# A decoder block on one core: the three order tables of the batch loop redrawn

## The diff under test

The three tables are drawn up anew. They hold the same tasks as before; SP's and POOL's instructions and the tables of the first batches, the end and the tail stay. With `PE_TASKS` the turn of the two `y_ps` banks changes too. In the functions `router` and `z1`, the wait for the reads of X3 is handed to `fill`, which leaves out those that the wait for the bank already covers. Of the tables a few lines stand here; from L1100 on, lines of the changed kernel have numbers one lower.

```diff
--- before.py
+++ after.py
@@ -56,56 +56,56 @@
 PE_TASKS = (
-    (26, "M", 14, 0), (26, "H", 1, 0), (26, "M", 15, 0), (26, "S", 0, 0), (26, "S", 0, 1), (26, "S", 1, 0),
-    (26, "S", 1, 1), (28, "S", 2, 0), (28, "S", 2, 1), (28, "H", 2, 0), (30, "M", 16, 0), (30, "PV", 6, 0),
...
+    (26, "M", 14, 0), (26, "H", 1, 0), (26, "M", 15, 0), (26, "H", 2, 0), (26, "S", 0, 0), (26, "S", 0, 1),
...
+    (62, "PJ", 0, 3), (62, "Z1", 1, 0))
 ACT_TASKS = (
...
+    (12, "QK", 3), (12, "GT", 0), (16, "ON", 0), (16, "SC", 0), (16, "ON", 1), (20, "AT", 0), (22, "G", 1),
...
 DVE_TASKS = (
...
-    (60, "EN", 0), (62, "M", 31), (62, "LN1A", 2), (62, "LN1A", 3))
...
+    (32, "M", 16), (32, "SU", 3), (32, "C", 5), (32, "O", 0), (32, "TN", 2), (34, "M", 17), (34, "SU", 4),
+    (38, "SU", 6), (40, "M", 20), (40, "O", 1), (42, "M", 21), (42, "LN3S", 0), (42, "SU", 7), (44, "M", 22),
...
+    (56, "M", 28), (56, "LN1A", 3), (58, "M", 29), (60, "M", 30), (62, "M", 31), (62, "EN", 0))
@@ -1097,11 +1097,12 @@
 
             def router(g, t):
                 y = y_of(g, "PJ", 0)
-                if t == 0 or t == 2 and is_last(g):
-                    for k in range(KT):
-                        taken(pe, g, "X3", t + k)
+                turned = [("X3", t + k) for k in range(KT)]
                 if t == 0:
-                    fill(pe, g, "PJ", 0)
+                    fill(pe, g, "PJ", 0, after=turned)
+                elif t == 2 and is_last(g):
+                    for u in turned:
+                        taken(pe, g, *u)
                 tok = slice(P * t, P * t + P)
                 both, one = y[:, 2 * E * t:2 * E * t + 2 * E], y[:, 2 * E * t:2 * E * t + E]
                 mm(both, xt_hi[:, 0, tok], proj_c[:, 0].rearrange("p a e -> p (a e)"), True, False)
@@ -1112,9 +1113,7 @@
                     last.then_inc(y_full, 1)
 
             def z1(g, n):
-                for j in range(KT):
-                    taken(pe, g, "X3", j + (KT * n if is_last(g) else 0))
-                y = fill(pe, g, "Z1", n)
+                y = fill(pe, g, "Z1", n, after=[("X3", j + (KT * n if is_last(g) else 0)) for j in range(KT)])
                 tok = slice(D * n, D * n + D)
                 mm3(y[:, 0:D], [(win1_hi[:, k, :], win1_lo[:, k, :], xt_hi[:, k, tok], xt_lo[:, k, tok])
                                 for k in range(KT)]).then_inc(y_full, 1)
```

## The program it belongs to

```python
x = x + attention(layernorm(x), Wq, bq, Wk, bk, Wv, bv, Wo)             # 16 heads of 16
x = x + cross_attention(layernorm(x) * gamma + beta, context, ...)      # 16 heads of 64, 64 context rows
x = x + ffn(layernorm(x), proj, C1, Win1, Wout1, C2, Win2, Wout2)

# attention: scores[q=0, k=-1] and scores[q=-1, k=0] are set to -1e9 before the softmax
# ffn, per token:
a = entmax15(layernorm(x @ proj))                       # router over 16 experts
h = gelu((concat(x, 1) @ Win1 * (a @ C1)) @ Wout1.T)    # rank 128, 1024 wide
y = (concat(h, 1) @ Win2 * (a @ C2)) @ Wout2.T
```

## Where the time went without the edit

| | |
|---|---|
| time, median of 3 runs | 1092.02 us (1083.95 to 1093.68) |
| time of the profiled execution | 1085.39 us |
| its span, first to last instruction | 1083.6 us |
| PE busy | 1000.3 us (92%) |
| DVE busy | 766.6 us (71%) |
| ACT busy | 619.3 us (57%), 62 table loads of 1283 ns in it |
| POOL busy | 149.2 us (14%) |
| mean granted clock of PE | 0.981 |
| chain that ended last | PE 66%, DVE 18%, issue 6%, ACT 4%, SP's queue 3% |

### Profiler output for the unedited kernel

One profiled execution on the slowest core, in us unless ns is written; L12 is line 12 of the kernel. 1 busy time (PEld: TensorE's weight loads), 2 busy tenths in 40 slices (PEclk: granted clock), 3 DMA queues, 4 the chain that ended last, 5 costly groups with the idle time before them and its releaser, 6 DMA issues.

```text
span 1083.6 us, 16347 instructions
## 1 busy us (share of the span) xinstructions
PE 1000.3 (92%) x5310; PEld 573.8 (53%) x5310; DVE 766.6 (71%) x1575; ACT 619.3 (57%) x848; POOL 149.2 (14%) x174
## 2 busy tenths in 40 slices
PE   5889998999989999899999998999889998998997
PEld 4434433546545745465555645474546544555764
DVE  3557554788788768876797669876897688637762
ACT  2345664654546666566647665666666656654532
POOL 2000000022011300121012200230012102111321
PEclk9899998999989999999999999999999999999999
DMA  6588675543230042111511051114211140021001
GB/s 159 149 238 255 187 222 164 170 146 108 55 113 12 21 155 61 50 31 31 183 52 29 12 180 44 35 25 140 75 49 30 30 166 21 1 107 50 1 1 39
DMA packets 91288, 97.41 MB, mean 90 GB/s; under 512 B 10547, under 2 KB 76790, under 8 KB 89174
## 3 DMA queue, kind: packets, MB, share of 16 engines
q1 hardware_dynamic: 91222, 96.63, 30.1%
HBM read 41.34 MB, written 29.36 MB: 65 GB/s over the span
## 4 chain that ended last, share of the span: by engine, by line
PE 66%; DVE 18%; issue 6%; ACT 4%; SPq 3%; DMA 1%; POOL 1%; DVEq 0%; ACTq 0%
PE y_ps L913 22%; PE x_ps L913 16%; PE pv_ps L913 8%; PE sm_ps L913 7%; PE st_ps L913 7%; DVE mx L1527 6%; PE y_ps L1073 3%; SPq L774 2%; PE y_ps L1040 1%; DVE stat L1547 1%; ACT probs L1336 1%; DMA pt<-in_L_xattn_w_out 1%; DVE x1t_lo L1517 1%; ACT xt_hi L1336 1%; DVE xt_lo L1517 1%
## 5 line engine op out<-in xcount | busy, mean ns | idle before, releaser
L1527 DVE TENSOR_REDUCE mx<-sm_ps 128x2 f32<-128x1024 f32 x256 | 312.7, 1221 | 123.6 <-PE sm_ps L913 118.4
L1336 ACT ACTIVATE probs<-st_ps 128x1024 f32<-128x1024 f32 x256 | 261.7, 1022 | 157.9 <-PE st_ps L913 141.6
L913 PE MATMUL pv_ps<-probs,v_all 128*32 128x512 f32 x1024 | 137.8, 616 | 0.4 <-ACT o_t L1336 0.4
L913 PE MATMUL sm_ps<-k_st,q_st 50*128 50x512 f32 x512 | 121.9, 471 | 12.7 <-DVE mx L1527 5.2
L913 PE MATMUL st_ps<-q_st,k_st 52*128 52x512 f32 x512 | 120.9, 467 | 6.6 <-ACT probs L1336 6.1
L913 PE MATMUL x_ps<-b_cat,pt 128*128 128x256 f32 x448 | 114.7, 388 | 0.3 <-ACT pt L1336 0.2
L913 PEld LDWEIGHTS sm_ps<-k_st,q_st 50*128 50x128 f32 x512 | 48.7, 186 | 108.0 <-DVE mx L1527 47.4
L913 PEld LDWEIGHTS st_ps<-q_st,k_st 52*128 52x128 f32 x512 | 48.6, 185 | 88.4 <-issue 44.4
L913 PEld LDWEIGHTS x_ps<-b_cat,pt 128*128 128x128 f32 x448 | 79.9, 189 | 23.2 <-issue 8.7
L913 PE MATMUL y_ps<-a_cat,xt_hi 128*128 128x512 f32 x240 | 83.6, 430 | 5.7 <-DVE xt_lo L1517 4.9
L677 POOL TENSOR_TENSOR px<-px,cst 128x512 f32<-128x512 f32 x56 | 58.0, 1043 | 197.1 <-DVE cst L1622 197.1
(11 more groups left out here) (300 smaller groups left out, 1696.2 us busy)
## 6 DMA issues: line engine op xcount, KB each, us to landing
a_scr<-a_cat SPq DMA_DIRECT2D x32, 512.0 KB, 5.1
a_cat<-a_scr SPq DMA_DIRECT2D x8, 2048.0 KB, 8.1
q_st<-qk_hi SPq DMA_DIRECT2D x128, 64.0 KB, 2.3
k_st<-qk_hi SPq DMA_DIRECT2D x128, 64.0 KB, 2.3
b_scr<-b_cat SPq DMA_DIRECT2D x8, 1024.0 KB, 5.2
b_cat<-b_scr SPq DMA_DIRECT2D x8, 1024.0 KB, 9.7
xa<-in_x SPq DMA_DIRECT2D x9, 512.0 KB, 3.7
q_st<-qk_lo SPq DMA_DIRECT2D x64, 64.0 KB, 2.3
```

The costliest lines, as they stand in the source:

```text
L913: return nc.tensor.matmul(dst, lhs, rhs, start=start, stop=stop, **kw)
L1336: return nc.scalar.activation(dst, src, f, **kw)
L1527: nc.vector.tensor_reduce(mx[:, c % 2, :].rearrange("p (m x) -> p m x", m=2)[:, :, col], sm_ps[:], axis=AX, op=ALU.max).then_inc(sm_taken, 1)
```

## Timing with the edit

Run time went down by 0.59%.

The changed kernel takes 1082.05 us (median of 20 runs, 1077.59 to 1090.12), the kernel before 1091.34 us over 20 runs. The ratio on record is 0.9941, with a 95% interval of 0.9921 to 0.9961: 0.6% less, some 6.4 us, clear of noise, and inside the 1% that was called no change. The two medians alone would make it 9.3 us, the two means 8.0; the record does not say how the ratio is formed. The forecast was 0.3% less.

What follows compares the result with a forecast made beforehand. DVE's chain bounds a pass up to the first cross score, PE the rest. Terms -0.8 - 0.95 - 0.3 + 0.5 + 0.45 + 0.4 = -0.7 us a pass, -3.5 in five: 1092.0 to 1088.5 us, range 1074 to 1102.

Steps and rivals of the forecast that it cites:

- H2 into the wait, -0.8: H2's three matmuls move into PE's 0.85 us wait ahead of the first cross score: -0.8 us a pass, at worst 0.
- First part, -0.95: DVE's chain up to the first cross score loses idle time: -0.95 us a pass, between -2.3 and +0.65.
- its first step: At the loop's turn, with EN0 last, M0 starts 2.5 us behind P0 instead of 3.48: 1.0 us won.
- The other two steps: DVE's waits ahead of M10 and M14 close, 1.3 us won; new DVE idle time in four places costs 1.35 us.
- LN2's factor as a cap: POOL makes LN2's factor behind `xo`, so a variance over 1.5 us sooner would only wait for `xo`.
- the -0.3: Second part: new spacing of P and M removes two waits of some 0.15 us, at M22 and M24.
- M21's +0.5: Second part: M21 waits for M20's reduce, now behind M19, two SU and LN1's mean: +0.5 us (0 to 1.2).
- +0.45 for the first Z1: Second part: the first Z1 comes sooner behind the copies of X3 and waits: +0.45 us (0 to 0.9).
- +0.4 for the table loads: Exponentials behind paired table loads with a gelu between, at P44, the next P0 and S4's bank: +0.4 us (0 to 1.5).
- GT0 at 0: The gelu pad ahead of P14's exponential makes P16 late by 0.1 us, hidden beside DVE's backlog: 0 (0 to 0.65).
- The slower rival, GT0: P16 is late by 1.5 us, the first part loses 1.5 us, +2.4 a pass in all: 1104 us; chance 0.17.
- the faster rival: Second-part costs don't arise, -2.05 us a pass, and PE's clock gives some back: about 1078.5 us; chance 0.31.

## Looking back

### Why the prediction was right, and where it was not

The sign, the size and the range held: 0.6% less against 0.3%, 1082 us in a range of 1074 to 1102. The mechanism was right in part only, and that the number came out is partly luck: the passes gave some 2 us where 3.5 were summed, and the clock, which the forecast left out, gave the larger part. By its own words, two of the three signs of being wrong came: the first part of the turned passes stayed over 49 us, and the clock moves the time more than the order does. The third did not: P16 waits 0.2 us.

- **H2 into the wait, -0.8:** right. The cross score follows H2 at once, and alone in the old order the move gives 0.6 us a pass.
- **First part, -0.95:** its first step failed. "M0 would start at -0.8 + 0.1 + 1.8 + 1.4 = 2.5 us behind P0" took the 1.41 us of issue as a fixed length that follows the last instruction, in all five passes. The stretch is some 3.4 us from the start of the last instruction that waits, it stands in the three turned passes alone, and before the change M31 and LN1's applications covered 2 us of it. With EN0's chain last, 3.3 us lie bare. So M0 came 0.8 us later instead of 1.0 sooner in the three turned passes, at 4.3 us behind P0. In the second pass it came at 1.1, which is the sum without its 1.4, and 0.9 us sooner than the 2.0 of the old order there. The other two steps nearly cancelled, as summed (-1.3 and +1.35): with the old end of the pass in the new order the first part takes 47.8 us without a turn, the old order 47.7. In the pass without a turn the first part fell by 1.2 us (47.8 to 46.6), with H2's 0.8 us of work in it. In the three turned ones it grew, from 49.2, 49.1 and 48.6 to 49.9, 50.7 and 49.8, the 50.7 with a stretch at the lower clock.
- **LN2's factor as a cap:** just not reached in the turned passes. POOL comes to it 0.39 us after `xo` in the fourth pass, where it had 1.69 us before; in the second pass it comes 0.12 us after it, and 0.10 before the change. The gaps ahead of M10 and M14 closed, as said.
- **Second part:** +0.25 was forecast (with H2's -0.8 and the -0.3), -0.4 came. M21's +0.5 was right: its wait is 0.50 us, and taking it away gave 0.7. The +0.45 for the first Z1 and the +0.4 for the table loads came to nothing: M21's 0.50 us is nearly all of PE's idle time in the second part. With M21's wait gone as well, the second part is 1.1 us below the old 67.9, which is the -0.8 and the -0.3.
- **GT0 at 0, the edits at 0:** right, each shown by a run. The slower rival, GT0, fell: P16 is 0.2 us late.

By passes at the full clock, two gained 1.5 us or so (the second by its rows, 115.7 to 114.1; the first has no undisturbed pass in either profile, so that is an inference), and the turned ones lost 0.2 to 0.7: some 2 us less in all. The runs agree roughly: a straight line through each series of time against mean granted clock, read at 0.980, gives 1084 to 1086 us for the three series of the kernel before, which lie on three chips, and 1082.0 for the change. On one chip, the changed order without GT0 has 1081.9 against 1084.2. The rest of the measured 6.4 us goes with the clock, which I had left to the faster rival. The change's 20 runs have 0.979 on average, the kernel before 0.972 to 0.975 in three series.

That H2's move raises the clock is shown by that move alone, above. Over all kernels it sorts the same way: those with H2 ahead of the cross scores average 0.977 to 0.983, those without 0.971 to 0.975. Where in the execution the clock is won is not shown. In the profile before, the two stretches at half clock in the second and third pass stood at the first cross scores (the earlier trace rows for one); the third stretch of the prediction's count, in the first pass, is twice as long, 6.8 us. In the profile after there is one in the second to the fifth pass, and it stands where the turn makes PE wait. But the old order with the edits alone has no stretch at its cross scores in these passes, and one behind the turn of the fourth (granted 0.51 from 650.2 to 653.6 us); each kernel has one profile, and they differ. Three windows of the changed kernel's fourth pass, the middle one the stretch:

```profile
647.00:651.40 4.40, 1.84 (x18) 1.43 (x21) 2.65 (x13) 0.46 (x2) 0.00 (x0) 0.99 0.26 64
651.40:654.80 3.40, 3.40 (x15) 1.08 (x16) 2.32 (x13) 1.89 (x3) 0.00 (x0) 0.50 0.02 5
654.80:658.00 3.20, 2.82 (x17) 1.98 (x16) 2.98 (x5) 2.23 (x4) 0.00 (x0) 1.00 0.11 30
```

PE was busy for 1.84 of 4.40 us ahead of it, with one wait of 2.56 us. The Trainium skill (TensorE: Matmul & The Clock Gate, "HAM oscillation — how this bites in real kernels") says that an engine which waits between bursts begins the next one throttled; its case is a wait for DMA, longer than the 2.56 us here. The trace agrees in some passes and not in others with the same waits: the third and fifth wait as long at the turn and keep the full clock. What decides between them stays open.

### What to carry to other kernels

Look for the turn of a loop on the engine that is the bound: compare a turned pass with the one that is entered without a branch before trusting a mean, and before counting one pass's rows five times. Writing the loop out on that engine alone gave more here (some 9 us) than the whole new order. Work that waits for nothing, put at the end of the body, hides part of the turn; here it hid 1.4 us of 3.3 and the order that this needed lost about as much in another pass. A move that fills a wait of PE can bring more than the wait's length, since the granted clock can rise with it: H2's move gave 3 us by the passes and about 4 by the clock. And a task moved by a new order can't be costed by moving it back: the tasks around it were placed for its new place.

### What the runs showed of the hardware

DVE's branch back at a loop's end takes 3.1 to 3.4 us until the sequencer's next instruction, in three kernels with different ends and in every turn; not taken, 0.1 us from the branch to the next instruction of the changed kernel. From the start of the last instruction with a wait it is 3.3 to 3.5 us to the first instruction of the next pass; the profile calls the idle part "issue". ACT's branch back takes 0.2 to 0.3 us to the next instruction of its sequencer; PE's is not in the trace. Why DVE's takes so much longer is not shown. The turns of PE's and ACT's loops could not be seen in the passes' lengths. The subtraction for `z_lo` took 1.54 us beside POOL's `xo` in the fourth pass before; in its new place, behind the end of `xo`, it takes 0.69 us. Where the changed kernel still has the two side by side, at 996.43 us, it takes 2.31.
